# One resident copy of the attention output in place of a four-tile ring, in a mixture-of-experts decoder layer

### Which function is being tuned?

```python
x = _layernorm(x + _L0_attn_ref(x, ...), axis=-1)
x = _layernorm(x + _L0_xattn_ref(x, ctx_1024, ...), axis=-1)      # called x2 in the kernel
x = _layernorm(x + _L0_ffn_ref(x, ...), axis=-1)

def _L0_ffn_ref(x, gate_w, W1, b1, W2, b2, sW1, sb1, sW2, sb2):
    top_w, sel = jax.lax.top_k(softmax(x_flat @ gate_w.T), 2)
    ...
    h = gelu(einsum('th,ehf->tef', x_flat, W1) + b1)
    y = einsum('tef,efh->teh', h, W2) + b2
    out = einsum('teh,te->th', y, combine)
    sh = gelu(x_flat @ sW1 + sb1)
    return out + sh @ sW2 + sb2
```

### What does the change do?

x2 is loaded once into 32 resident tiles: four in `x_first`, 28 in `x_rest`. `x_rest` lies over the weights of experts 0 and 1 in `w_all`, which replaces `w1` and `w2`. Seven loads of four tiles replace the ring's 32 loads and eight block loads (tiles 0 to 3 come in an eighth, issued earlier). The first ten shared blocks and the scatter both read the resident tiles. GpSimd and VectorE write all labels once. Tiles 19 to 31 are scattered first; expert 1's weights are requested after these, expert 0's in the tenth shared block after the rest. Block 9 is worked third.

```diff
+EARLY = GROUP
+ORDER_OF_SHARED = (0, 1, FIRST_SHARED - 1, *range(2, FIRST_SHARED - 1), *range(FIRST_SHARED, SHARED_BLOCKS))
+SCATTERED_FIRST = TILES * FIRST_SHARED - 1
...
+        x_first = sb("x_first", [P, EARLY, ROW])
-        x2_ring = [sb(f"x2_ring{k}", [P, ROW]) for k in range(RING)]
...
+        scope.append(resident)
+        x_rest = sb("x_rest", [P, BATCH - EARLY, ROW])
+        scope.pop()
+        resident.close()
         scope.append(routing)
+        w_all = sb("w_all", [P, EXPERTS, 2, PARTS, MATRIX], F16)
...
SyncE:
+            def load_resident(g):
+                sp.dma_start(resident_tiles(GROUP * g, GROUP)[:, :, 0:DIM], tiles_of(x2_dram, GROUP * g)).then_inc(tiles_in[g], 16)
...
             def first_phase(i, half, par):
...
+                store_before(0, i, par)
+                if i == FIRST_SHARED - 2:
+                    sp.wait_ge(scattered[0], 2 * 16 * (BATCH - SCATTERED_FIRST))
+                    sp.wait_ge(scattered[1], 2 * 16 * SCATTERED_FIRST)
                     for k in range(2):
+                        load(1, k, k)
...
-            for k in range(EARLY, RING):
-                load_tile(k)
+            for g in (1, 4, 5, 6, 7, 2, 3):
+                load_resident(g)
...
GpSimd:
-            for b in range(BATCH):
-                g = b % RING
-                pool.wait_ge(ring_loaded[g], 16 * (b // RING) + 16)
-                if b >= RING:
-                    pool.wait_ge(labelled, b - RING + 1)
...
+            for late, tiles in enumerate((range(SCATTERED_FIRST, BATCH), range(SCATTERED_FIRST))):
+                for b in tiles:
+                    pool.wait_ge(tiles_in[b // GROUP], 16)
+                    for place in (place1, place2):
+                        pool.indirect_dma_start(xs_rows, bass.IndirectOffsetOnAxis(place[:, b:b + 1], 0), resident_tiles(b, 1)[:, 0, :],
+                                                None).then_inc(scattered[late], 16)
...
ScalarE:
+            EXPERTS_OF = {0: 2, 1: 3, 2: 4, 3: 5, 4: 6, 5: 7, 6: 1, FIRST_SHARED - 1: 0}
...
                     for b in range(1, BANKS):
                         hidden(q, par, b)
...
+                        if part == 0 and i in EXPERTS_OF and b == (1 if i else 2):
+                            e = EXPERTS_OF[i]
+                            if e < 2:
+                                act.wait_ge(scattered[1 - e], 2 * 16 * (BATCH - SCATTERED_FIRST if e == 1 else SCATTERED_FIRST))
+                                act.wait_ge(xsT_ps, FIRST_SHARED if e == 0 else 3)
+                                act.wait_ge(x_biased_ready, FIRST_SHARED if e == 0 else 3)
+                            load_expert(e)
```

More of the change, by code:

```diff
@@ L47 @@
 HALF = GROUP // 2
-RING = 4
-EARLY = 2
+EARLY = GROUP
+ORDER_OF_SHARED = (0, 1, FIRST_SHARED - 1, *range(2, FIRST_SHARED - 1), *range(FIRST_SHARED, SHARED_BLOCKS))
+SCATTERED_FIRST = TILES * FIRST_SHARED - 1
 BANKS = HC // 2
@@ L85, in decoder @@
     with ExitStack() as ctx:
-        attention, routing, combining, experts = (ExitStack() for _ in range(4))
+        attention, resident, routing, combining, experts = (ExitStack() for _ in range(5))
         scope = [ctx]
@@ L227, in decoder @@
         ones_sq = sb("ones_sq", [P, P])
-        labels = earlier[:, 0:2 * BATCH].rearrange("p (b k) -> p b k", k=2)
         steps = sb("steps", [P, EXPERTS, MOST])
@@ L235, in decoder @@
         codes = [sb(f"codes{h}", [P, (BLOCKS - 2) // 2]) for h in range(2)]
-        w1 = sb("w1", [P, PARTS, EXPERTS, DC, HID], F16)
-        w2 = sb("w2", [P, PARTS, EXPERTS, HC, DIM], F16)
         scope.pop()
@@ L309, in decoder @@
         biases_in = sem("biases_in")
-        ring_loaded, scattered = ([sem(f"{name}{k}") for k in range(RING)] for name in ("ring_loaded", "scattered"))
+        tiles_in = [sem(f"tiles_in{g}") for g in range(GROUPS)]
+        scattered = two_sems("scattered")
+        tokens_set = sem("tokens_set")
         y_loaded, sent = map(two_sems, ("y_loaded", "sent"))
@@ L314, in decoder @@
         xs_loaded = two_sems("xs_loaded")
-        x_biased_ready, first_labelled, labelled = map(sem, ("x_biased_ready", "first_labelled", "labelled"))
+        x_biased_ready = sem("x_biased_ready")
         xsT_ps, x_high_ready, xsT_ready = map(sem, ("xsT_ps", "x_high_ready", "xsT_ready"))
@@ L338, in tiles_of, with resident_tiles @@
             return dram[bass.ds(n, GROUP), :, :].rearrange("k p d -> p k d")
+        def resident_tiles(b, n):
+            return x_first[:, b:b + n, :] if b < EARLY else x_rest[:, b - EARLY:b - EARLY + n, :]
         def block_of(dram, n):
@@ L473, in _ @@
             load_max_piece(1)
-            def load_tile(k):
-                sp.dma_start(x2_ring[k][:, 0:DIM], x2_dram[k]).then_inc(ring_loaded[k], 16)
+            def load_resident(g):
+                sp.dma_start(resident_tiles(GROUP * g, GROUP)[:, :, 0:DIM], tiles_of(x2_dram, GROUP * g)).then_inc(tiles_in[g], 16)
             def load_ahead():
@@ L486, in load_ahead @@
                     sp.wait_ge(x2_stored[s], 16 * TILES)
-                for k in range(2):
-                    sp.dma_start(xs[k][:, :, 0:DIM], block_of(x2_dram, TILES * k)).then_inc(xs_loaded[k], 16)
+                load_resident(0)
                 sp.dma_start(b1_all[:, :, :], b1T).then_inc(biases_in, 16)
                 sp.dma_start(b2_all[:, :, :], b2.partition_broadcast(P)).then_inc(biases_in, 16)
-                for k in range(EARLY):
-                    load_tile(k)
             def stage_of(what, i, s, r, again):
@@ L547, in _ @@
             sp.wait_ge(logits_ready, BATCH)
-            SOURCES = ((x2_dram, 0), (xs_dram, 0), (x2_dram, TILES * FIRST_SHARED))
+            SOURCES = (None, (xs_dram, 0), (x2_dram, TILES * FIRST_SHARED))
             def load(part, i, par):
                 count, before = PARTS_OF[part]
-                if part == 1 and not (isinstance(i, int) and i < 2):
-                    sp.wait_ge(xsT_ready, before + i)
+                if part == 1:
+                    if not (isinstance(i, int) and i < 2):
+                        sp.wait_ge(xsT_ready, before + i)
                 else:
                     sp.wait_ge(xsT_ps, before + i - 1)
[L558 to L562, removed]
+                    if i > 1:
+                        sp.wait_ge(x_biased_ready, FIRST_SHARED + i - 1)
                 if part == 2 and i < 2:
@@ L571, in store @@
                 count, before = PARTS_OF[part]
+                n = ORDER_OF_SHARED[i] if part == 0 else FIRST_SHARED + i
                 for t in range(TILES):
                     sp.wait_ge(ys_ready, TILES * (before + i) + (t + 1))
-                    sp.dma_start(tile_of(sh_dram, TILES * i + (TILES * FIRST_SHARED if part == 2 else 0) + t), ys[par][:, t, :]
+                    sp.dma_start(tile_of(sh_dram, TILES * n + t), ys[par][:, t, :]
                                  ).then_inc(ys_stored[par], 16)
@@ L586, in load_after @@
                 if isinstance(i, int) and i + 2 >= count:
-                    if part < 2:
-                        load(part + 1, i + 2 - count, par)
+                    if part == 1:
+                        load(2, i + 2 - count, par)
                 else:
                     load(part, i + 2, par)
[L592 to L597, removed]
             def first_phase(i, half, par):
[L600 to L603, removed]
+                store_before(0, i, par)
+                if i == FIRST_SHARED - 2:
+                    sp.wait_ge(scattered[0], 2 * 16 * (BATCH - SCATTERED_FIRST))
+                    sp.wait_ge(scattered[1], 2 * 16 * SCATTERED_FIRST)
                     for k in range(2):
[L605 to L615, removed]
+                        load(1, k, k)
             def routed_phase(i, half, par):
@@ L626, in load_shared @@
                 for n in range(2 * k, 2 * k + 2):
-                    q = n if n < FIRST_SHARED else n + BLOCKS
+                    q = ORDER_OF_SHARED.index(n) if n < FIRST_SHARED else n + BLOCKS
                     sp.wait_ge(ys_stored[q % 2], 16 * TILES * (q // 2 + 1 - (n >= FIRST_SHARED) * ROUTED_OF[q % 2]))
@@ L762, in bias @@
                                    b2_all[:, SHARED, :].unsqueeze(1).broadcast_to([P, TILES, DIM]), ALU.add).then_inc(x_biased_ready, 1)
[L764 to L767, removed]
+            for b, tiles in ((0, x_first), (EARLY, x_rest)):
+                pool.iota(tiles[:, :, TOKEN], pattern=[[P, BATCH - EARLY if b else EARLY]], base=P * b, channel_multiplier=1,
+                          allow_small_or_imprecise_dtypes=True)
+            pool.drain().then_inc(tokens_set, 1)
             pool.wait_ge(places_ready, 1)
-            for k in range(RING):
-                pool.tensor_copy(x2_ring[k][:, DIM:], labels[:, k, :]).then_inc(first_labelled, 1)
-            pool.wait_ge(first_labelled, RING)
-            for b in range(BATCH):
-                g = b % RING
-                pool.wait_ge(ring_loaded[g], 16 * (b // RING) + 16)
-                if b >= RING:
```

(44 more changed lines are left out.)

### Where does the old version spend its time?

How to read it: one execution, slowest core, us unless ns; L and a number is a source line. 1 busy time by engine, 2 the same in 40 slices (tenths; PEclk the granted TensorE clock), 3 DMA queues, 4 the chain that set the end, 5 groups by cost and what they waited for, 6 DMA issues and landing times.

```text
span 1467.8 us, 31853 instructions
## 1 busy us (share of the span) xinstructions
PE 1301.2 (89%) x10688; PEld 977.3 (67%) x10689; DVE 1019.4 (69%) x2123; ACT 696.8 (47%) x1601; POOL 476.5 (32%) x439
## 2 busy tenths in 40 slices
PE   4588999999999999999769687999999999999860
PEld 1355565666566666666448576889899899897650
DVE  4799888888888888885457454666666666665766
ACT  1254566666666666665324332444444444443332
POOL 4434434443454434442005551111121121111222
PEclk7899999999999999999869898999999999999985
DMA  5656333443334333430086861111111111110357
GB/s 184 178 167 178 106 101 98 132 129 109 117 121 132 120 100 98 132 109 12 8 301 232 273 199 61 47 48 44 50 41 44 44 47 44 50 38 27 122 161 230
DMA packets 105217, 162.75 MB, mean 111 GB/s; under 512 B 10301, under 2 KB 84542, under 8 KB 104896
## 3 DMA queue, kind: packets, MB, share of 16 engines
q1 hardware_dynamic: 93984, 128.27, 28.9%
q0 software_dynamic: 6816, 16.86, 3.2%
q10 hardware_dynamic: 4352, 16.78, 3.2%
HBM read 102.47 MB, written 61.23 MB: 112 GB/s over the span
## 4 chain that ended last, share of the span: by engine, by line
PE 46%; issue 22%; DVE 9%; POOLq 8%; POOL 7%; DMA 5%; DVEq 2%; ACT 1%; SPq 0%; ACTq 0%
PE up_psum L1631 16%; PE down_psum L1638 15%; POOLq L714 7%; PE ps_cross L1456 3%; PE ps_self L1456 2%; POOL xs_dram L778 2%; POOL rstd L697 2%; PE xT_psum L1615 2%; DMA xs<-x_dram 2%; PE ps_self L1483 1%; PE ps_cross L1483 1%; DVE piece_max L1144 1%; PE ps_cross L1565 1%; DMA xs_dram<-x_ring,row_of 1%; DVE minus_max L1091 1%
## 5 line engine op out<-in xcount | busy, mean ns | idle before, releaser
L942 ACT ACTIVATE hid<-up_psum,b_now,unscale 128x256 f32<-128x256 f32 x440 | 224.6, 561 | 353.8 <-PE up_psum L1631 320.5
L1638 PE MATMUL down_psum<-w,hid_parts 128*128 x1872 | 255.3, 273 | 0.0
L1631 PE MATMUL up_psum<-xsT,w 128*128 128x256 f16 x1872 | 255.3, 273 | 0.0
L704 POOL TENSOR_TENSOR qk_rn<-qk_ss,minus_half 128x32 f32<-128x32 f32 x32 | 173.8, 5432 | 188.7 <-DVE qk_ss L1060 188.7
L790 POOL DMA_INDIRECT y_dram<-ys,row_of x78 | 77.9, 999 | 377.2 <-DVE ys L1384 374.1
L1638 PEld LDWEIGHTS down_psum<-w,hid_parts 128*128 128x128 f16 x1872 | 183.2, 98 | 21.2
L1631 PEld LDWEIGHTS up_psum<-xsT,w 128*128 x1872 | 183.2, 98 | 20.8
L1209 DVE TENSOR_SCALAR hid_parts<-hid,scale 128x512 f16<-128x512 f32 x220 | 108.9, 495 | 122.6 <-ACT hid L942 122.4
L1211 DVE SCALAR_TENSOR_TENSOR hid_parts<-hid,scale,hid_parts 128x512 f16<-128x512 f32 x220 | 167.7, 762 | 16.6
L866 ACT ACTIVATE S<-ps_cross,minus_max 128x128 f32<-128x128 f32 x512 | 139.2, 387 | 21.4 <-DVE minus_max L1091 21.3
L697 POOL TENSOR_TENSOR rstd<-mv,minus_half 128x1 f32<-128x1 f32 x96 | 54.8, 571 | 247.4 <-DVE mv L1010 247.3
(11 more groups left out here) (190 smaller groups left out, 2109.2 us busy)
## 6 DMA issues: line engine op xcount, KB each, us to landing
w_piece<-W SPq DMA_DIRECT2D x36, 512.0 KB, 3.9
w_piece<-W SPq DMA_DIRECT2D x48, 384.0 KB, 4.1
w_parts<-w_split SPq DMA_DIRECT2D x48, 384.0 KB, 3.3
w<-w_parts ACTq DMA_DIRECT2D x16, 1024.0 KB, 8.6
xs_dram<-empty SPq DMA_DIRECT2D x12, 903.0 KB, 5.8
xs<-xs_dram SPq DMA_DIRECT2D x39, 258.0 KB, 2.7
y_in<-y_dram SPq DMA_DIRECT2D x16, 512.0 KB, 6.3
x_in<-x SPq DMA_DIRECT2D x32, 128.0 KB, 2.1
```

Source lines behind the costliest of these rows:

```text
L704: pool.tensor_tensor(qk_rn[s][:, :], qk_ss[s][:, :], minus_half[:, :].broadcast_to([P, 2 * HEADS]), ALU.pow).then_inc(units_ready, 1)
L942: a = act.activation(hid[b % 2][:, at, :], up_psum[:, b, at * ROWS_OF:(at + 1) * ROWS_OF], ACT.Gelu, bias=b1_now[par][:, m:m + 1], scale=u ...
L1631: t = pe.matmul(up_psum[:, b, at:at + ROWS_OF], w1_of(e, a, c, m), xsT[par][:, x, c, :], start=(k == 0), stop=(k == len(products) - 1))
L1638: d = pe.matmul(down_psum[t][:, 0:DIM], hid_parts[par][:, h, m, t * P:(t + 1) * P], w2_of(e, a, m), start=(m == 0 and k == 0), stop=(m == ...
```

### How long did it take before?

| what | value |
|---|---|
| time, median of 3 runs (lowest to highest) | 1471.96 us (1471.91 to 1472.14) |
| the profiled execution: its own time, and its span | 1469.5 us, 1467.8 us |
| TensorE busy over the span, mean granted clock | 89%, 0.943 |
| first transposes of the first shared block | 750.57 us |
| first scatter | 775.70 us |
| scatters: count, busy time, mean of one | 64, 66.7 us, 1042 ns |
| loads of experts' weights: count, size, median to landing | 16, 1024 KB, 8.6 us |
| granted clock in 840:860 and 860:880 us | 0.83, 1.00 |
| share of the DMA engines' time in 780:800, 800:820, 820:840 us | 0.88, 0.92, 0.70 |

### What was expected?

The prediction took TensorE as bound by transfers, with the scatter chain setting the end after the change. The routed tile 24.5 us earlier and weights 2 us late sum to about -23 us: 1449 us, range 1441 to 1459.

### Did it help?

The edit saved 1.7% of the run time.

The changed kernel took 1446.59 us (median of 4 runs, 1445.98 to 1447.53), against 1471.93 us before (4 runs): a ratio of 0.983, 95% interval 0.9813 to 0.9847, about 25 us less. The profiled execution's span fell from 1467.8 to 1444.8 us, 23.0 us less. Nearly all of that is there when the first product of the first routed block starts: at 901.42 us before, at 878.63 us after, 22.8 us earlier.

A forecast was written before the change was run, and what follows sets the result against it.

The forecast's parts named there:

- bound by transfers: From the first shared to the first routed block, TensorE waits 22.9 us for x2 tiles and 9.6 us for scattered rows.
- its waits for x2 tiles go: In the shared blocks, reading a resident copy removes TensorE's four waits for x2 tiles, 22.9 us in total.
- the scatter chain, freed of its waits, ends 24.5 us earlier: On GpSimd, without ring-load and label waits, the last scatter is issued at 861 us instead of 885.5.
- The pace without waits: GpSimd's time per scatter without waits, taken as 1.36 us; 63 such steps follow a start at 775 us.
- still waits some 12 us for the first routed tile: At the first routed tile, TensorE waits some 12 us, since the tile needs all 64 scatters and comes at 866 us.
- The forecast's 853: TensorE alone would reach the first routed tile at about 853 us: 890.89 - 22.9 - 8.4, less clock losses.
- clock losses: Between shared and routed blocks, each long TensorE wait costs a little more afterwards; the clock granted in 840:860 is 0.83.
- the last expert's weights come near 879 us and cost some 2 us: Requested near 871 us in the last shared block, landing 7 to 9 us later, some 2 us after TensorE wants them.
- The forecast sum: Whole kernel: -24.5 us for the earlier routed tile, +2 us for the last expert's weights, about -23 us.
- The way to the other side: Weights, resident loads and scatters choke the DMA engines: scatters at 2.1 us, last at 907 us, 1496 us total; slower 0.05.

### Why the forecast time came, and where its steps failed

The main cause of the measured gain is that the scatter no longer reads from a ring of four tiles that must be reloaded and labelled. GpSimd's 64 scatters then follow each other at 1.29 us instead of 1.74, the last is issued at 856.3 us instead of 885.5, and the first routed block starts 22.8 us earlier. Two runs show it. With the blocks loading x2 a second time but the scatter reading the resident copy, the kernel took 1447.45 us (ratio 0.9857), about as the change. With the blocks reading resident tiles but the scatter reading the ring, it took 1467.92 us (ratio 0.999): no gain in time. That run kept the change's late weights, which hide a part: at the first routed tile it was 9.7 us ahead of the kernel before and 16.3 us behind the change. With the block loads of the kernel before issued from ScalarE's queue and its ring kept, the tile came 8.3 us earlier, much the same. So of the 26.0 us by which the change brings this tile forward, some 16 to 18 are the ring's hold on the scatters, and some 8 to 10 come with TensorE's waits for x2 tiles, which the ring's reloads caused by way of SyncE's queue.

The prediction was 1449 us (1441 to 1459); the kernel took 1446.59. Point by point:

- The forecast held that TensorE is bound by transfers and that its waits for x2 tiles go. They went, from 22.9 us to none. But most of that was not slow transfer. In the kernel before, SyncE waited 77.9 us for scatters ahead of ring reloads, and block loads stood behind these. With the block loads issued from ScalarE's queue instead, and nothing else of the change, TensorE waited 1.5 us for x2. That alone gave a ratio of only 0.9963, as the wait at the first routed tile grew from 8.4 to 14.9 us.
- It held that the scatter chain, freed of its waits, ends 24.5 us earlier. This mechanism came as forecast. The pace without waits was 1.29 us where 1.36 was read off, so the last scatter came at 856.3 us instead of 861.
- It held that TensorE, there at about 853 us, still waits some 12 us for the first routed tile, as the scatter chain sets the end. This step failed. TensorE waited 1.2 us. It arrived at 864.91 - 1.21 = 863.7 us: in the second shared block it waited 6.9 us for VectorE, which was still computing the routing, and then ran at half clock. Before, the wait for the third block's tiles lay over the same stretch and hid this; subtracting TensorE's waits one by one missed it.

```profile
771.88 1.12 PE L1615 MATMUL xT_psum<-ident,xs 128*128 128x128 f32 x4 [6.19 <-DMA xs<-x_dram]
```

The run whose blocks load x2 again shows that the two waits cover each other. A wait of 5.3 us for the third block's tiles was back, the waiting for VectorE fell to 0.3 us, and the routed tile came no later: 112.9 us after the first transposes of the shared blocks, against 114.3 in the change. So removing this one of the x2 waits brought nothing. The forecast's 853 also held 6.6 us of clock losses (890.89 - 22.9 - 8.4 is 859.6) that it worked out from no row. And SyncE asked for the routed rows at 862.1 us because it first stored block results that TensorE produces. With the scatters 3.9 us later the tile came only 0.6 us later. After the change TensorE and its stores set this point, with 3.3 us of slack for the scatters.
- It held that the last expert's weights come near 879 us and cost some 2 us. This term was too small. They landed at 877.4, but TensorE wanted them at about 873.4, when it had finished the last product ahead, and not near 877: from the routed tile's transposes to there it took 8.5 us, less than a whole block. The wait was 5.2 us, and four groups of products ran slower behind it (1.28 to 1.49 us instead of 0.82). With the resident copy moved over experts that are needed later, this wait was gone and the profiled span was 6.3 us shorter.
- The forecast sum was -23 us, the span's change -23.0 us. That they agree so closely is luck. The routed tile came 26.0 us earlier and not 24.5, and 3.2 us of that were lost again by the first routed product and not 2. Forecast and measured time of the routed tile (866 and 864.9 us) lie close by two different chains that happen to end together, the scatters on paper and TensorE with SyncE in the trace.
- The way to the other side, DMA engines choked until scatters issue at 2.1 us each, did not come. In the trace before the longest scatter took 1.50 us, so no row stood behind the 2.1. The engines were 0.89 to 0.95 busy in 780:840 after, and the pace stayed at 1.29 us:

```profile
780.00:800.00 20.00, 20.00 (x179) 17.60 (x178) 14.18 (x34) 8.11 (x16) 15.12 (x17) 0.98 0.89 315
800.00:820.00 20.00, 20.00 (x186) 18.00 (x184) 12.97 (x25) 8.23 (x17) 15.42 (x16) 1.00 0.92 301
820.00:840.00 20.00, 20.00 (x186) 17.98 (x185) 12.52 (x24) 8.83 (x18) 15.12 (x17) 1.00 0.95 312
```

These are windows of the changed kernel: busy us (instructions) of TensorE, its weight loads, VectorE, ScalarE and GpSimd, then granted clock, DMA share and GB/s.

How the ring's price divides between ScalarE's labels and SyncE's reloads is not settled: with GpSimd writing the labels the ratio was 0.9961, but the copies themselves held GpSimd for 7.0 us and its waits for them 7.8 us. Nor does any run take back the new order of the shared blocks and of the scattered tiles alone.

### What carries over to other kernels?

When one in-order queue serves both a pipeline that waits for a far event and loads that could go at once, the loads wait too; but freeing them moves much of the wait to the next thing that the slow pipeline feeds: here 21 us of waits for x2 tiles went, the wait at the first routed tile grew from 8.4 to 14.9 us, and the time fell by 0.4%. Find the chain that everything joins, here the scatters, and take the waits out of that. Before subtracting an engine's waits from its timeline, ask what else was unfinished under each of them; and a buffer laid over something that is loaded last should lie over what is needed last.

### What did the runs show of the hardware?

- Scatters of 128 rows kept a pace of 1.29 us while the DMA engines were 0.89 to 0.95 busy and moved 301 to 315 GB/s. In 840:860, with the engines 0.53 busy, it was the same 1.29 us, so in this kernel the busier engines did not slow their issue.
- Two waits of 3.74 and 3.18 us, one soon after the other, were followed by products at 1.2 GHz, half clock (six in 1.49 us instead of 0.82), until about 781 us; the granted clock of 760:780 was 0.77. The 5.2 us wait ahead of the routed blocks was followed by four groups, of which three took 1.46 to 1.49 us and the fourth 1.28. A wait's price was thus more than its length.
